# The router's bias: from TensorE products to an addition on VectorE

### What is the reference?

```python
x = x + attn(layernorm(x), Wk, Wq, Wv)          # x: 4 x 1024 x 128, float32
xf = layernorm(x).reshape(-1, 128)              # 4096 tokens
logits = xf @ router_w.T + expert_bias          # 4096 x 8
rw, sel = jax.lax.top_k(logits, 2)
rw = jax.nn.softmax(rw, axis=-1)
# out = sum over the 2 chosen experts of rw * ffn_e(xf), plus 2 shared ffn's
```

### What does the change do?

The host lays the bias out over all 128 partitions, so that the loaded `smalls` tile holds it in every one (the tile's size is the same). VectorE adds it to the four tiles' logits, from PSUM into a new SBUF tile `score_e`, and waits for that addition; `max` and `max_index` read `score_e` in place of the bank. The bias products, the bias split with its five VectorE instructions, and their semaphore go; each tile's logits product starts and stops its own accumulation.

```diff
-        bias_row = smalls[0:1, 3 * C + E:3 * C + E + GT * E]
+        bias_t = smalls[:, 3 * C + E:3 * C + E + GT * E]
-        bias_b = sb("bias_b", [1, 3, GT * E], BF16)
-        bias_l = sb("bias_l", [1, 2, GT * E])
+        score_e = sb("score_e", [P, GT * E])
...
-            def bias_split():
-                ve.wait_ge(s_small, 16)
-                own.link(ve.tensor_copy(bias_b[:, 0, :], bias_row))
-                own.link(ve.tensor_tensor(bias_l[:, 0, :], bias_row, bias_b[:, 0, :], ALU.subtract))
-                own.link(ve.tensor_copy(bias_b[:, 1, :], bias_l[:, 0, :]))
-                own.link(ve.tensor_tensor(bias_l[:, 1, :], bias_l[:, 0, :], bias_b[:, 1, :], ALU.subtract))
-                ve.tensor_copy(bias_b[:, 2, :], bias_l[:, 1, :]).then_inc(S["bias"], 1)
...
             def top_two(g):
                 after(ve, "lg", g)
+                own.link(ve.tensor_tensor(score_e[:], bank(7, GT * E), bias_t, ALU.add))
                 for t in range(GT):
-                    own.inc(ve.max(top[:, t, :], bank(7, E, t * E)))
+                    own.inc(ve.max(top[:, t, :], score_e[:, t * E:t * E + E]))
                 own.wait()
                 for t in range(GT):
-                    own.inc(ve.max_index(topi[:, t, :], top[:, t, :], bank(7, E, t * E)))
+                    own.inc(ve.max_index(topi[:, t, :], top[:, t, :], score_e[:, t * E:t * E + E]))
...
-                if n == 6:
-                    bias_split()
...
             def logits(g):
                 b = g // 2
                 after(pe, "t2o", g)
-                after(pe, "bias", 0)
-                for s in range(3):
-                    pe.matmul(bank(7, GT * E), ones_b[0:1, :], bias_b[:, s, :], start=s == 0, stop=False)
                 for t, tile in enumerate(TILES[g % 2]):
-                    last = pe.matmul(bank(7, E, t * E), x2T[:, b * TB + tile, :], router_t, start=False, stop=t == GT - 1)
+                    last = pe.matmul(bank(7, E, t * E), x2T[:, b * TB + tile, :], router_t, start=True, stop=True)
                 last.then_inc(S["lg"], 1)
...
-    bias = np.zeros((dim, 4 * experts), np.float32)
-    bias[0] = np.tile(inputs["L0_ffn_expert_bias"], 4)
+    bias = np.tile(np.asarray(inputs["L0_ffn_expert_bias"], np.float32), (dim, 4))
```

More of the change, by code:

```diff
@@ L264, in build @@
         S = {n: sem("s_" + n) for n in (
-            "pool own passed ident const bias whi wlo x2hi x2lo xlo "
+            "pool own passed ident const whi wlo x2hi x2lo xlo "
             "mm mt st1 pow1 norm1d shift1 norm1 fill fo score nmax prob pT pTout pv x2 "
```

### What did one profiled run look like?

One profiled execution on the slowest core, in us unless ns is written; L12 is line 12 of the kernel. 1 busy time (PEld: TensorE's weight loads), 2 busy tenths in 40 slices (PEclk: granted clock), 3 DMA queues, 4 the chain that ended last, 5 costly groups with the idle time before them and its releaser, 6 DMA issues.

```text
span 307.3 us, 7307 instructions
## 1 busy us (share of the span) xinstructions
PE 292.9 (95%) x2144; PEld 256.1 (83%) x2145; DVE 207.7 (68%) x786; ACT 175.9 (57%) x331; POOL 155.1 (50%) x180
## 2 busy tenths in 40 slices
PE   1999989999999999899999999999999999999996
PEld 1567767778878777788888999999999999988885
DVE  4566789866756778485897666666666665447876
ACT  2597578647865453843333877777777777533330
POOL 6200305647665575747650077777777777740000
PEclk9999999999999999999999999999999999999999
DMA  7913125101110111101232133333333331009942
GB/s 198 336 48 98 35 70 173 55 1 52 38 52 27 46 36 35 47 27 52 97 131 71 52 96 104 98 109 103 102 101 100 103 84 53 21 16 294 303 142 70
DMA packets 31962, 28.25 MB, mean 92 GB/s; under 512 B 3864, under 2 KB 28577, under 8 KB 31937
## 3 DMA queue, kind: packets, MB, share of 16 engines
q1 hardware_dynamic: 27520, 19.47, 22.8%
q0 software_dynamic: 4416, 8.47, 8.5%
HBM read 15.37 MB, written 13.20 MB: 93 GB/s over the span
## 4 chain that ended last, share of the span: by engine, by line
PE 87%; DVE 6%; ACT 3%; DMA 1%; POOL 1%; issue 1%; SPq 0%; DVEq 0%
PE ps L982 11%; PE ps L1196 11%; PE ps L984 11%; PE ps L983 11%; PE ps L1131 9%; PE ps L1046 9%; PE ps L1019 7%; PE ps L1033 5%; PE ps L1001 3%; PE ps L1174 3%; PE ps L1067 3%; ACT prob L445 2%; PE ps L1005 2%; DMA smalls<-small 1%; PE ps L997 1%; DVE nmax L633 1%
## 5 line engine op out<-in xcount | busy, mean ns | idle before, releaser
L408 POOL DMA_INDIRECT ybuf<-yrow,yid x74 | 73.2, 989 | 40.5 <-DVE yrow L910 21.2
L387 POOL DMA_INDIRECT xbuf<-xrow,pos x64 | 63.1, 985 | 21.0 <-issue 18.0
L898 DVE TENSOR_TENSOR ehid<-esil,ps 128x512 f32<-128x512 f32 (+1 forms) x39 | 25.8, 661 | 33.8 <-ACT esil L556 33.7
L982 PE MATMUL ps<-gT_hi,w_slot 128*128 128x256 f32 (+1 forms) x156 | 46.9, 301 | 0.1
L519 ACT ACTIVATE sil<-ps 128x512 f32<-128x512 f32 x32 | 19.2, 599 | 46.3 <-PE ps L984 44.5
L984 PE MATMUL ps<-gT_hi,w_slot 128*128 128x256 f32 (+1 forms) x156 | 43.8, 281 | 0.0
L983 PE MATMUL ps<-gT_lo,w_slot 128*128 128x256 f32 (+1 forms) x156 | 43.8, 281 | 0.0
L568 ACT ACTIVATE w_slot<-w_parts 128x1024 fp32r x39 | 41.0, 1052 | 0.4 <-issue 0.4
L1196 PE MATMUL ps<-w_dn,ehid 128*128 x296 | 39.7, 276 | 0.2 <-issue 0.2
L1046 PE MATMUL ps<-v_sb,pT 128*128 128x129 f32 x288 | 37.9, 277 | 0.6 <-DVE x_all L644 0.4
L556 ACT ACTIVATE esil<-ps 128x512 f32<-128x512 f32 (+1 forms) x39 | 22.4, 575 | 27.8 <-PE ps L984 27.8
(11 more groups left out here) (157 smaller groups left out, 576.9 us busy)
## 6 DMA issues: line engine op xcount, KB each, us to landing
xg<-xbuf SPq DMA_DIRECT2D x35, 130.0 KB
raw<-wall SPq DMA_DIRECT2D x10, 256.0 KB, 2.7
xrow<-ybuf SPq DMA_DIRECT2D x8, 256.0 KB, 5.5
xbuf<-padrow SPq DMA_DIRECT2D x15, 130.0 KB, 3.3
out<-x_all SPq DMA_DIRECT2D x7, 256.0 KB, 2.8
x_all<-x SPq DMA_DIRECT2D x3, 512.0 KB, 7.0
w_dn<-wall SPq DMA_DIRECT2D x1, 1280.0 KB, 8.6
ybuf<-yrow,yid POOLq DMA_INDIRECT x74, 2.3
```

The source lines that it names most:

```text
L387: pl.indirect_dma_start(out=xbuf, out_offset=bass.IndirectOffsetOnAxis(ap=pos[:, g, n:n + 1], axis=0), in_=xrow[k][b % 2][:, tile, :], in_ ...
L408: pl.indirect_dma_start(out=ybuf, out_offset=bass.IndirectOffsetOnAxis(ap=yid[q][:, k:k + 1], axis=0), in_=yrow[q][:, k, :], in_offset=Non ...
L982: pe.matmul(dst, a_lo, b_hi, start=True, stop=False)
```

### What were the times without the change?

| | before |
|---|---|
| median of 3 runs | 309.3 us (309.08 to 309.86) |
| profiled execution: its time, its span | 309.38 us, 307.3 us |
| TensorE busy | 292.9 us, 95% of the span |
| VectorE busy | 207.7 us, 68% |
| ScalarE busy | 175.9 us, 57% |
| GpSimd busy | 155.1 us, 50% |
| chain that ended last | TensorE 87%, VectorE 6%, ScalarE 3% |
| TensorE's granted clock | 1.0 |

### Did it help?

New time over old: 0.9881, so faster.

| | before | after |
|---|---|---|
| median of 6 runs each, same chip | 309.42 us (309.08 to 309.86) | 305.72 us (305.33 to 306.67) |
| ratio, 95% interval | | 0.9881 (0.9867 to 0.9894) |
| profiled execution: its time, its span | 309.38 us, 307.3 us | 305.58 us, 303.6 us |

The account below looks back on a forecast made before the run. The prediction took TensorE, busy for 95% of the span, to bound the kernel. Its terms, -0.9 - 1.3 + 0.2 + 0.2 = -1.8 us, gave 307.5 us, with a range of 306.7 to 308.8 us.

Parts of the forecast that it names:

- The split, 0.9 us: Attention stage, ahead of a row maximum: removing VectorE's bias split takes 0.9 us off the chain of waits.
- The products, 8 x 0.16 = 1.3 us: Eight router groups on TensorE: removing the three bias products ahead of the logits saves 0.16 us each, 1.3 us in all.
- The addition, 0.4 us given back: VectorE's bias addition in eight groups: costs 0.2 us in the first group and 0.2 us where little room is left.
- The slow side: Addition ahead of a row maximum TensorE waits for in every group: 1.6 us back, about 310.0 us; chance of slower 0.06.

### Why was the forecast right in kind and half the size?

**The outcome.** The kernel went from 309.4 to 305.7 us, mainly because TensorE no longer goes from weights of 128 rows to weights of one row and back in each of eight router groups. From the attention products to the next scores a group took 1.63 us before and 1.26 us after, 0.37 us less. The seventh group, which TensorE reaches from idleness, gained 0.17 us, so the eight gained 2.7 us. With the three one-row products put back alone, writing where nothing reads, the changed kernel lost 3.0 us of its 3.7 us (308.9 us, where the kernel before took 309.6 us on the same chip). The bias split is the smaller part: put back alone it made 306.7 us, 1.0 us more.

**The split, 0.9 us: right.** It was read from the chain of waits, where VectorE's five small instructions stood between the shift and a row maximum for which TensorE sat idle. Put back, it takes 0.91 us in the chain and 1.0 us in the median, and TensorE is 0.91 us later behind it.

**The products, 8 x 0.16 = 1.3 us: the step that failed.** The prediction took a group's cost as the time from the first bias product's start to the first logits product's start, and said that TensorE runs on behind without a gap. The 0.16 us are right; the gaps lie outside that interval. The product that followed the attention products started 0.10 us later than it does now, because the one-row weights were loaded only when their product began; and the logits' first weights, of 128 rows again, were loaded only when theirs began, after which the next scores started 0.92 us later instead of 0.81 us. So 0.10 + 0.16 + 0.11 = 0.37 us. Both loads stood in the rows of weight loads before the change: each starts together with its own product, where the logits' load now starts 0.11 us ahead. Over the eight groups the term is 2.7 us and not 1.3 us, which is 1.4 us of the 1.9 us by which the forecast gain of 1.8 us fell short of 3.7 us.

**How much of it is the number of rows.** With the bias products stretched to 128 rows (zeros below the first), and everything else as before, the stretch fell from 1.63 to 1.42 us and the kernel from 309.5 to 307.7 us. With one one-row product in place of three the stretch was still 1.57 us, and the kernel's time did not measurably change (ratio 0.9993, 0.9983 to 1.0004). So of the 0.37 us some 0.2 us are the change of rows: the 0.10 us ahead of the bias products, and half of the 0.16 us. The other 0.16 us, kept by the 128-row form, are 0.08 us for the three products themselves and 0.08 us for a logits load that starts only 0.03 us ahead of its product; the late logits load is thus for the most part no effect of the rows. The Trainium skill, "TensorEngine Tiling", section "Key Properties", says that changing the tiling mode drains TensorE. The trace fits that, as the one-row weights' load no longer runs ahead, but no run shows a drain itself, or that a one-row product counts as such a mode. The Trainium skill, "TensorE: Matmul & The Clock Gate", section "Why this matters for your kernels", says that a single product on 32 rows takes as long as one on 128; for one row the trace agrees (171 ns against 176 ns), so the one-row form saved nothing to set against the switch.

**The addition, 0.4 us given back: right.** The prediction charged 0.2 us for the first group, where the search is on the chain, and 0.2 us for groups with little room. TensorE's lead falls by 0.18 us behind the first group and by 0.19 us behind the last tile, where the search of the seventh group now ends the wait of the rank product; the same two falls stand in the trace of the kernel that has the addition and the one-row products. Elsewhere the addition (0.22 us with its wait) is hidden. In the two other groups that are searched at the first tile of a batch, the row maximum behind the search had waited about 0.3 us for TensorE's scores (0.28 and 0.30 us), and the addition fits into that. With the addition done four times the kernel took 307.9 us, 2.15 us more, and the time appeared in just these four groups: all of it in two of them, all but some 0.2 us in the other two.

**The slow side did not come.** It needed the addition in front of a wait of TensorE in every group. Only two groups have it so; four others show nothing even with four additions, and two have room for one.

**What stays open.** The terms measured in the traces are 0.9 + 2.7 - 0.4 = 3.2 us. Of the 3.7 us between the two traces 0.38 us are there at 12 us already, before anything that was changed; in other traces the same point falls up to 0.5 us ahead of and 0.1 us behind that of before, so it is put down to the start and not to the change. The medians also differ by 3.7 us, with an interval of 3.3 to 4.1 us, so the sum lies at their lower edge, and they are too coarse to test it closer. Why a load of one-row weights, or of 128-row weights behind them, does not run ahead is not shown. The 0.16 us that 128-row bias products keep were read from the trace and not tried by themselves; that these products are bfloat16 between float32 ones may have a part in them.

### What carries over to other kernels?

Price a small matmul by the whole stretch, from the start of the product ahead of it to the start of the one behind its neighbours, and look at the weight loads: one that starts only together with its own product is not hidden. Here a first one-row product of 32 columns between products of 128 rows cost 0.31 us, though its own record is 0.18 us; where such a product can't be moved to another engine, try filling it up with zero rows to 128, which saved 0.2 us a group here. Before adding work to an engine that seems to have room, look for its next wait on the bounding engine: an addition of 0.22 us cost nothing where VectorE waited 0.3 us for TensorE's scores behind it, and nearly its full time (0.18 and 0.19 us) where TensorE waited for VectorE.

### What was not expected of the hardware?

Three bias products with 128 rows took less of TensorE's time than the same three with one row: 1.42 us against 1.63 us for the stretch, though the records of the single products are almost the same (176 ns and 171 ns). The second and third one-row product cost about 0.03 us each, the first 0.31 us with the two loads that start only together with their products.
